# Strassen's block scheme for the head projections of a linear-attention layer

## What was changed

The projections of a head are computed for a pair of weight matrices (k and q, then v and g) and both batches at once, by the Winograd form of Strassen's scheme. The 2x2 blocks of the weights are (matrix) x (half of the features), those of x are (half of the features) x (batch). Seven block products of 2 feature blocks each (6 matmuls of 512 columns) stand in place of eight. They accumulate in three PSUM banks: bank X takes P1, then P6, P7 and P4 on top of it, and is copied out by ScalarE after each of the first three; bank Z takes P5, is added to a copy by VectorE, takes P3 on top, and is added again; bank Y2 takes P2 and is added once. Silu and Sigmoid then run in place in SBUF, or from bank X for the fourth result.

GpSimd forms four sums of weight blocks for each pair, and the splits of the weights grow from 4 blocks of 512 columns to 14 of 256 columns for a head. The sums of x blocks are made once, at the start of stage C: VectorE makes them from the rows, TensorE turns them, ScalarE and VectorE split them. The score pieces share two banks in place of three, the scores and values are shifted against the units (one batch's scores now run in the same head's second half), the norm weight is multiplied into the output weights. Static buffers are moved, and some of stages A and B are freed for stage C. The diff, cut:

```diff
+            cw_stage = [cut_f(2, KB, P) for _ in PAIRS_OF]
+            o_stage = cut_f(D)
+            cw_sum = cut_f(4, HALF_K * P)
+            cw_hi, cw_lo = ([cut_r(7, HALF_K, P) for _ in PAIRS_OF] for _ in range(2))
+            o_hi, o_lo = cut_r(D), cut_r(D)
+            sum_hi, sum_lo = cut_r(3, HALF_K, SEQ), cut_r(3, HALF_K, SEQ)
+            kq, cv_whole = cut_f(4, SEQ), cut_f(2, SEQ)
...
+            X_B, Y2_B, Z_B, V_B, S_B, Y_B, O_B, SUM_BANK = 0, 1, 2, 3, 4, 6, 7, 4
+            LAST_O = (S_B, S_B + 1, V_B, Y2_B)
+            TAIL_O = (O_B, X_B, Y2_B, Z_B)
+            K0, K1, Q0, Q1 = range(4)
...
-                def unit(k, n, b, h):
-                    i = "kqvg".index(k)
-                    if b == 0:
-                        e.wait_ge(c_ready[k], h + 1)
-                    if late(n * 4 + i, 2):
-                        e.wait_ge(c["unit_out"], n * 4 + i - 1)
-                    r = slice(b * SEQ, (b + 1) * SEQ)
-                    for a in range(KB):
-                        m = three(e, banks[U + i % 2][:], c_hi[k][:, a, :], c_lo[k][:, a, :], x_hi[:, a, r],
-                                  x_lo[:, a, r], a == 0, a == KB - 1)
-                    m.then_inc(c["unit_made"], 1)
...
+                first, second = slice(0, HALF_K), slice(HALF_K, KB)
+                batch0, batch1 = slice(0, SEQ), slice(SEQ, TOK)
+                x_block = {"B11": (x_hi[:, first, batch0], x_lo[:, first, batch0]),
+                           "B21": (x_hi[:, second, batch0], x_lo[:, second, batch0]),
+                           "B22": (x_hi[:, second, batch1], x_lo[:, second, batch1]),
+                           "T1": (x_hi[:, first, batch1], x_lo[:, first, batch1])}
+                for j in range(3):
+                    x_block[f"T{j + 2}"] = (sum_hi[:, j, :, :], sum_lo[:, j, :, :])
+                def product(g, bank, w, b, start):
+                    hi, lo = x_block[b]
+                    for a in range(HALF_K):
+                        op = three(e, banks[bank][:], cw_hi[g][:, w, a, :], cw_lo[g][:, w, a, :], hi[:, a, :], lo[:, a, :],
+                                   start and a == 0, a == HALF_K - 1, True)
+                    return op
+                def p1(g, h):
+                    n = h * 2 + g
+                    e.wait_ge(cw_ready[g], h * 3 + 1)
+                    if late(n, 1):
+                        e.wait_ge(c["unit_out"], h * 8 + (2 if g else -1))
+                    product(g, X_B, A11, "B11", True).then_inc(c["x_made"], 1)
+                def p2(g, h):
+                    n = h * 2 + g
+                    if late(n, 1):
+                        e.wait_ge(c["summed"], n * 3 - 2)
+                    product(g, Y2_B, A12, "B21", True).then_inc(c["y2_made"], 1)
+                def p5(g, h):
+                    n = h * 2 + g
+                    e.wait_ge(cw_ready[g], h * 3 + 3)
+                    if late(n, 1):
+                        e.wait_ge(c["summed"], n * 3)
+                    else:
+                        e.wait_ge(c["t_ready"], 8)
+                    product(g, Z_B, WS1 + S1, "T1", True).then_inc(c["z_made"], 1)
+                def p6(g, h):
+                    e.wait_ge(c["copied"], (h * 2 + g) * 3 + 1)
+                    product(g, X_B, WS1 + S2, "T2", False).then_inc(c["x_made"], 1)
+                def p7(g, h):
+                    e.wait_ge(c["copied"], (h * 2 + g) * 3 + 2)
+                    product(g, X_B, WS1 + S3, "T3", False).then_inc(c["x_made"], 1)
+                def p4(g, h):
+                    e.wait_ge(c["copied"], (h * 2 + g) * 3 + 3)
+                    product(g, X_B, A22, "T4", False).then_inc(c["x_made"], 1)
+                def p3(g, h):
+                    e.wait_ge(c["summed"], (h * 2 + g) * 3 + 2)
+                    product(g, Z_B, WS1 + S4, "B22", False).then_inc(c["z_made"], 1)
...
-                def step(h, b, units, n, attend, project):
-                    m, o = n - 1, n - 2
-                    if attend:
-                        turn_values(m)
-                    for k, i in (("k", 0), ("q", 1), ("v", 2), ("g", 3)):
-                        if units:
-                            unit(k, n, b, h)
-                        if attend and k == "v":
-                            values(m)
-                        if is_int(n, 0) and k == "q":
-                            second_half2(e, "tensor")
-                        if project:
-                            out_tile(o, h - 1, b, i)
-                        if attend and k == "k":
-                            scores(m, 1 - b)
...
+                def turn_sums(e):
+                    e.wait_ge(c["t_rows_done"], 4)
+                    for j in range(8):
+                        if j >= 4:
+                            e.wait_ge(c["t_ready"], j - 3)
+                        for i in range(CHUNKS):
+                            op = e.transpose(banks[SUM_BANK + j % 4][:, chunk(i)],
+                                             t_rows[:, j // 2, i, j % 2 * P:(j % 2 + 1) * P], identity[:])
+                        op.then_inc(c["t_turned"], 1)
...
+                def body(h):
+                    units, attend, old = not is_int(h, HEADS), late(h, 1), late(h, 2)
+                    a = h - 1
+                    if not units:
+                        tail(a)
+                        return
+                    if attend:
+                        turn_values(a, 0)
+                    p1(0, h)
+                    if old:
+                        out_tile(a - 1, 1, 0)
+                    p2(0, h)
+                    if is_int(h, 0):
+                        second_half2(e, "tensor")
+                        turn_sums(e)
+                    if attend:
+                        scores(a, 1, 0)
+                        scores(a, 1, 1)
+                    p5(0, h)
+                    if old:
+                        out_tile(a - 1, 1, 1)
+                    if attend:
+                        values(a, 0)
+                    p6(0, h)
+                    if attend:
+                        scores(a, 1, 2)
+                    if old:
+                        out_tile(a - 1, 1, 2)
+                    p7(0, h)
+                    if attend:
+                        turn_values(a, 1)
+                    if old:
+                        out_tile(a - 1, 1, 3)
+                    p4(0, h)
+                    p3(0, h)
+                    if attend:
+                        values(a, 1)
+                    p1(1, h)
+                    if attend:
+                        out_tile(a, 0, 0)
+                    p2(1, h)
+                    scores(h, 0, 0)
+                    scores(h, 0, 1)
+                    p5(1, h)
+                    if attend:
+                        out_tile(a, 0, 1)
+                    p6(1, h)
+                    scores(h, 0, 2)
+                    if attend:
+                        out_tile(a, 0, 2)
+                    p7(1, h)
+                    if attend:
+                        out_tile(a, 0, 3)
+                    p4(1, h)
+                    p3(1, h)
...
+                def copy(g, h, i, dst):
+                    n = h * 2 + g
+                    e.wait_ge(c["x_made"], n * 4 + i + 1)
+                    e.activation(dst, banks[X_B][:], ACT.Copy).then_inc(c["copied"], 1)
...
+                def sum_rows():
+                    half0, half1 = slice(0, CHUNKS), slice(CHUNKS, TILES)
+                    k0, k1 = slice(0, D // 2), slice(D // 2, D)
+                    e.tensor_tensor(t_rows[:, 0, :, :], acc[:, half1, k0], acc[:, half0, k0], ALU.subtract
+                                    ).then_inc(c["t_rows_done"], 1)
+                    e.tensor_tensor(t_rows[:, 2, :, :], acc[:, half1, k1], acc[:, half1, k0], ALU.subtract
+                                    ).then_inc(c["t_rows_done"], 1)
+                    e.wait_ge(c["t_rows_done"], 1)
+                    e.tensor_tensor(t_rows[:, 1, :, :], acc[:, half1, k1], t_rows[:, 0, :, :], ALU.subtract
+                                    ).then_inc(c["t_rows_done"], 1)
+                    e.wait_ge(c["t_rows_done"], 3)
+                    e.tensor_tensor(t_rows[:, 3, :, :], acc[:, half0, k1], t_rows[:, 1, :, :], ALU.subtract
+                                    ).then_inc(c["t_rows_done"], 1)
+                def sums_low():
+                    for j in range(8):
+                        e.wait_ge(c["t_hi"], j + 1)
+                        e.tensor_tensor(t_dst(sum_lo, x_lo, j), banks[SUM_BANK + j % 4][:], t_dst(sum_hi, x_hi, j).bitcast(F32),
+                                        ALU.subtract).then_inc(c["t_ready"], 1)
+                def add(dst, bank, copies, made, count):
+                    e.wait_ge(c["copied"], copies)
+                    e.wait_ge(c[made], count)
+                    e.tensor_tensor(dst, dst, banks[bank][:], ALU.add).then_inc(c["summed"], 1)
...
+                        if old:
+                            add_output(e, a - 1, 1, 3, O_B)
```

(199 more changed lines are left out.)

413 lines of the change are left out of this document (219 added, 194 removed).

## The program it belongs to

```python
qkv = silu(x @ qkv_w.T)              # x: (2, 512, 512), qkv_w: (3*32*128, 512)
q, k, v = per head, (512, 128) each
# in blocks of 32 tokens with a running state, equal to one causal product:
attn = ((q @ k.T) * decay_of_head) @ v
xf = attn * rsqrt(mean(attn * attn over all heads) + 1e-5)
y = (sigmoid(x @ gate_w.T) * (norm_w * xf)) @ out_w.T   # out_w: (512, 32*128)
```

## Baseline

| | |
|---|---|
| time, median of 3 | 3044.75 us (3041.84 to 3044.96) |
| the profiled execution's own time | 3037.97 us |
| its span | 3036.2 us |
| TensorE busy | 2935.5 us (97%) |
| VectorE / ScalarE / GpSimd busy | 62% / 43% / 50% |
| chain of waits, by engine | TensorE 92%, VectorE 5% |

### Its profile

The page is one execution under the profiler, slowest core; times in us unless marked ns, Lnnn a source line. Parts: engine busy times, 40 slices in busy tenths (PEclk is TensorE's granted clock), DMA queues, the critical chain, the costliest instruction groups (busy, mean ns, idle before and its releaser), DMA issues.

```text
span 3036.2 us, 60416 instructions
## 1 busy us (share of the span) xinstructions
PE 2935.5 (97%) x22212; PEld 2562.8 (84%) x22212; DVE 1896.1 (62%) x3926; ACT 1293.3 (43%) x2312; POOL 1526.2 (50%) x1478
## 2 busy tenths in 40 slices
PE   7999999999799999999998999999999999999898
PEld 6888888888699998989997888888888888888686
DVE  5667666676667776767776455555555555555656
ACT  4445444454322222212221655565665565555322
POOL 7777777777777777777773222222222222222000
PEclk9999999999899999999999999999999999999899
DMA  3111111100233332332321111111111111110111
GB/s 96 39 45 24 44 23 38 44 17 10 62 94 87 87 83 86 86 83 75 93 73 43 42 41 41 41 41 41 41 54 49 41 41 41 41 41 28 52 52 36
DMA packets 173491, 159.57 MB, mean 53 GB/s; under 512 B 53168, under 2 KB 137264, under 8 KB 173328
## 3 DMA queue, kind: packets, MB, share of 16 engines
q1 hardware_dynamic: 117552, 91.06, 9.8%
q10 hardware_dynamic: 15552, 56.63, 5.4%
q0 software_dynamic: 40224, 9.60, 3.4%
HBM read 150.50 MB, written 6.68 MB: 52 GB/s over the span
## 4 chain that ended last, share of the span: by engine, by line
PE 92%; DVE 5%; ACT 1%; issue 1%; DMA 0%; DVEq 0%; SPq 0%; ACTq 0%
PE bank L399 24%; PE bank L401 23%; PE bank L400 23%; PE bank L968 18%; PE bank L560 2%; DVE bf_code L1224 1%; DVE acc L1143 1%; PE bank L1419 1%; DVE plain_code L1234 0%; DVE stats L244 0%; PE bank L317 0%; ACT plain_a L629 0%; DVE x_lo L234 0%; PE bank L952 0%; DMA acc<-in_x_dram 0%
## 5 line engine op out<-in xcount | busy, mean ns | idle before, releaser
L787 POOL DMA_INDIRECT gathered_rows<-in_codebook_dram,codes_at x1232 | 1224.1, 994 | 376.8 <-issue 375.0
L968 PEld LDWEIGHTS bank<-bf_code 128*128 128x128 bf16 x10560 | 593.5, 98 | 23.5 <-issue 19.8
L968 PE MATMUL bank<-bf_code 128*128 128x128 bf16 x10560 | 602.4, 220 | 10.3 <-DVE bf_code L1224 10.3
L1689 POOL TENSOR_TENSOR rounded_c<-plain_c,rounded_c 128x512 fp32r<-128x512 f32 x128 | 174.0, 1360 | 628.6 <-ACT rounded_c L1498 628.5
L399 PE MATMUL bank<-x_hi,rounded_c 128*128 128x512 f32 x1024 | 410.4, 401 | 5.4 <-ACT plain_c L1519 2.8
L401 PE MATMUL bank<-x_hi,rounded_c 128*128 128x512 f32 x1024 | 401.3, 392 | 0.0
L400 PE MATMUL bank<-x_lo,rounded_c 128*128 128x512 f32 x1024 | 400.9, 392 | 0.0
L1595 DVE TENSOR_TENSOR plain_c<-plain_c,bank 128x512 f32<-128x512 f32 x256 | 175.4, 685 | 219.9 <-PE bank L401 219.8
L399 PE MATMUL bank<-rounded_a 128*128 128x512 f32 (+3 forms) x768 | 273.1, 356 | 10.6 <-DVE rounded_a L731 8.2
L1095 ACT ACTIVATE fp_code<-plain_code,row_shift 128x1024 f16<-128x1024 int32 x110 | 126.1, 1146 | 348.8 <-DVE bf_code L1224 282.8
L401 PE MATMUL bank<-rounded_c 128*128 128x512 f32 (+3 forms) x768 | 266.1, 346 | 0.0
(11 more groups left out here) (139 smaller groups left out, 5562.4 us busy)
## 6 DMA issues: line engine op xcount, KB each, us to landing
plain_code<-in_picked_rows_dram ACTq DMA_DIRECT2D x108, 512.0 KB
plain_c<-in_qkv_w_dram SPq DMA_DIRECT2D x96, 256.0 KB, 3.3
gathered_rows<-in_codebook_dram,codes_at POOLq DMA_INDIRECT x1232
plain_a<-in_w_q_dram SPq DMA_DIRECT2D x8, 1024.0 KB, 5.2
plain_a<-in_w_o_dram SPq DMA_DIRECT2D x8, 1024.0 KB, 5.3
plain_c<-in_gate_w_dram SPq DMA_DIRECT2D x32, 256.0 KB, 2.7
plain_c<-in_out_w_dram SPq DMA_DIRECT2D x32, 256.0 KB, 2.6
plain_c<-in_decay_dram SPq DMA_DIRECT2D x32, 256.0 KB, 2.6
```

The source lines that it names most:

```text
L787: e.indirect_dma_start(gathered_rows[0:m, t % 2, k, c * CODE:(c + 1) * CODE], None, codebook, bass.IndirectOffsetOnAxis(ap=codes_at[0:m, t ...
L968: op = e.matmul(banks[G_BANK + q % PICK_RING][:, g * P:(g + 1) * P], row_hot[:, q // 2 % 2, b, at:at + P], part[:, b, :], start=(b == 0 an ...
L1689: e.tensor_tensor(c_lo[k], c_stage[k], c_hi[k].bitcast(F32), ALU.subtract).then_inc(c_ready[k], 1)
```

## A guess before measuring

Stage C was taken as bound by TensorE: 3045 us less 88 of matmuls, plus 35 of waits in heads and 18 at the start, gives 3010, rounded to 3008 us, between 2972 and 3040; faster 0.86, within 0.2% 0.06, slower 0.08.

## Measured

The kernel now needs 2.3% more time.

The changed kernel takes 3108.73 us, median of 4 runs (3106.73 to 3115.02), against 3043.3 us for the kernel before: a ratio of 1.0228 (95% interval 1.0197 to 1.0259), some 65 us slower. The profiled execution has a span of 3106.8 us, 70.6 us over that of before.

A forecast was written before the change was run, and what follows sets the result against it.

The forecast's parts named there:

- The change removes 88 us of matmuls: Stage C projections: 384 of 3072 matmuls go, each adding 0.23 us; with four transposes, 2.76 us of each head's roughly 36.
- Fewer table loads bring nothing: ScalarE in stage C: two table loads a head in place of four, 1283 ns each, save nothing; ScalarE isn't the limit.
- Waits inside a head cost 1 to 1.5 us, 35 us in all: Each stage C head: TensorE waits for in-order ScalarE copies and VectorE adds between products, 1 to 1.5 us, about 35 us.
- The start costs 18 us and the tail 3: Stage C's start: x sums and splits before the first P5, about 18 us; longer tail some 3 us, partly hidden.
- The strongest way named to a slower kernel: In-order VectorE and ScalarE miss hand-overs by 0.5 us each, 2.5 to 3 us a head; 3055 us; slower 0.08.
- VectorE's total (25 of 33 us): VectorE in each stage C head: with six more adds it would work about 25 us of 33.

## Review

### Why the prediction was wrong

The forecast was 3008 us, faster; the kernel became 65 us slower (3043.3 to 3108.7 us). The main cause: with fewer matmuls, TensorE loses 3.7 us in each head by waiting for work of VectorE, ScalarE and GpSimd, where before it waited for nothing, and that outweighs the 2.8 us of matmuls saved. A slower matmul step from the new buffer addresses adds about 25 us.

How the 3.7 us are worked out: the old scheme in the new layout took 36.35 us a head without a wait; 12 matmuls fewer at 231.4 ns leave 33.6 us; the changed kernel's mean is 37.3. The trace shows 2.6 of the 3.7 us as idle time. The rest lies around the stops: a matmul is listed for 0.39 us, though the next one normally starts 0.23 us after it, so about 0.16 us of each stop counts as busy, and the first step behind a wait took 0.34 us in place of 0.23. Over the 31 bodies the trace difference of +40.7 us is thus 85 us of matmuls saved (31 x 12 x 227.6 ns), 3 us of output tiles that moved from the first of them to the tail, 14 us of slower steps (31 x 120 matmuls of 512 columns x 3.8 ns), and 114 us, the rest, of waits.

Point by point:

- *The change removes 88 us of matmuls.* Held: 384 matmuls of 512 columns are gone, at a step of 0.23 us.
- *Fewer table loads bring nothing.* Nothing speaks against it, and no run tested it: 65 in place of 128, with ScalarE busy for 124 of 200 us.
- *Waits inside a head cost 1 to 1.5 us, 35 us in all.* This step failed; it is the mis-sized term of the sum. It was 3.7 us a head, 114 us over the 31 bodies, three times as much. The neighbourhood was named rightly, around P7 and P4, with the output add in VectorE's order, but the wait was put at P3 for the product's add. There TensorE idled only 0.2 us a head. It waited ahead of P3: 1.2 us in the first half of a head at the output tile between P7 and P4, for the one output bank, and 1.2 us in the second half at P7, for ScalarE's copy of bank X. Three parts were missed:
  - The burst in the first half: the scores' high parts wait until the values of batch 0 are done, so that some 5 us of ScalarE and VectorE work fall ahead of one output add. This is read from the chain of waits; no run took the burst away.
  - The weight load in SyncE's order behind the output weights, which made the copy of bank X late in the second half. Moved ahead, it took 0.3 us off a head, most of it in the four slow heads of 37.9 to 39.6 us (three of them with a fall of the clock behind a long wait), and nothing off the total (3108.3 us, with stages A and B 7 us longer in its trace): in place of that wait TensorE waited 1.05 us for the output bank.
  - GpSimd, behind that wait: with the load moved, VectorE's 384-column subtractions with both inputs in SBUF took 1165 ns on average (884 in the changed kernel, 555 before the change). With GpSimd's weight sums and splits cut to 16 columns as well they took 618 ns, the head went from 36.96 to 35.65 us, and the kernel to 3065.5 us.

  With VectorE's output adds cut to 16 columns instead, the wait of the second half went too and that of the first fell from 1.17 to 0.66 us: the head went to 35.13 us and the kernel to 3047.0 us. Both cuts at once gave no more (35.13 us, 3044.5 us), so 1.5 us a head stay lost with both. The prediction priced VectorE's work at its durations before and left GpSimd out of the sum.
- *The start costs 18 us and the tail 3* (the 3 us were not in the sum). Held in sum: +14.8 and +6.5 us. The agreement is less exact than it looks, as work moved between the parts: 12 projections (2.8 us) are gone from head 0, one batch's values with their transposes (about 2 us) went from it to the tail in the end, and the tail got four output tiles more (2.8 us). By these numbers, an estimate, the start's new work and waits cost nearly 20 us. The chain of the start shows the four VectorE operations and the turns as forecast, and then the split of the weights' sums:

```profile
1675.25 1.22 DVE plain_c L1798
...
1678.78 1.23 DVE plain_c L1806
...
1680.15 5.35 PE bank L1539 x24
...
1688.11 2.35 POOL rounded_c L1976
...
1690.51 0.80 PE bank L400
1691.30 0.43 PE bank L401
```

  TensorE idled 6.8 us for the row sums and up to 4.2 us for the split, and then its matmuls came 0.43 us apart, the lower of its two clocks (1.2 GHz), with a granted clock of 0.77 from 1640 to 1700 us in place of 0.86.
- *Nothing was put down for the moved buffers.* A missing term: the diff's first lines dropped two paddings and moved three buffers. That part alone, in the kernel before, cost 0.83% (0.54 to 1.12), 25 us.

The strongest way named to a slower kernel, hand-overs missed by 2.5 to 3 us a head, is what came, with a little more of it and the layout on top. It had a chance of 0.08. The prediction took comfort from VectorE's total (25 of 33 us), though its work comes in a burst that only starts when the values are done.

What stays open: which address sets the matmul step. Whether another order of VectorE's queue, with nothing left out, gives the waits back was not run, and what makes up the last 1.5 us a head was read from a chain of waits and not removed. Stages A and B, with the same instructions and the same layout, took 1666 to 1675 us in the traces of the seven kernels in that layout (one of them 384 bytes higher); that spread isn't explained.

### What to carry to other kernels

When the engine at 100% gets less work, look at what its helpers do in the gap between a product and its next use, instruction by instruction in their order, and not at their busy share: here 12 matmuls less (2.8 us) made room for 3.7 us of waits while VectorE was 65% busy. A hand-over through one bank that cost nothing between units of 12 matmuls cost 1.2 us a time between products of 6. And two cuts that each take away the same wait don't add up: look for each wait by its place in the head before and after a cut. Time a diff's buffer moves by themselves.

### What the hardware showed unexpectedly

VectorE's subtractions with both inputs in SBUF were held up while GpSimd worked: two that take 1.24 us took 3.36 us and ended 0.4 us after a GpSimd split of 1024 columns (2.47 us) that ran meanwhile. The one that started behind the split's beginning took 2.76 us, the same in each of 22 heads. With the output adds cut to 16 columns it started 0.05 us ahead of the split and took 0.55 us, and with the split cut to 16 columns 0.58 us. So which of the two began first made 2.2 us. VectorE's adds with one input in PSUM kept their time in the same heads (679 and 681 ns, 685 before). The Trainium skill, in "Advanced Engine Details and Errata", section GPSIMD Details, states that GpSimd shares a read and a write interface with VectorE and conflicts with instructions that have two SBUF inputs. The trace agrees: 1165 ns on average with GpSimd's weight work and 618 ns without it, for 384 columns, both with the load moved.

The matmul step depends on where the buffers lie, or on something that moves with them: 227.6 ns in stage C before, 231.6 ns with the same instructions and other addresses, and 231 to 232 ns in the six other kernels in that layout, at a granted clock of 0.99 to 1.00.
